# Two layers of a graph network: the node passes' row statistics and second sums, per tile

## The diff under test

The moments are made by one aggregate instruction per tile, which leaves mean and variance, in place of four instructions per step with three drains among and ahead of them; root and shift read its result. The second sum of layer 1 is made per tile, one tile behind the evacuation, in place of one instruction per step. Each per-tile sum has a drain ahead of it.

```diff
-        s.halves = sb("halves", [P, SL, B, 2])
-        s.gap = sb("gap", [P, SL, B])
-        s.m2 = sb("m2", [P, SL, B])
+        s.mv = sb("mv", [P, SL, B, 2])
...
-            act.activation(s.std[:, k, 0:t], s.m2[:, k, 0:t], ACT.Sqrt, bias=s.T.eps[:, 0:1],
-                           scale=1.0 / s.S.IN).then_inc(s.rooted, 1)
+            act.activation(s.std[:, k, 0:t], s.mv[:, k, 0:t, 1], ACT.Sqrt, bias=s.T.eps[:, 0:1]).then_inc(s.rooted, 1)
...
         def moments_of(step):
-            k, t = step % SL, s.tiles(step)
-            stats, gap, halves = s.stats[:, k, 0:t, :], s.gap[:, k, 0:t], s.halves[:, k, 0:t, :]
-            v.drain()
-            v.tensor_tensor(gap, stats[:, :, 1], stats[:, :, 4], ALU.subtract)
-            v.tensor_tensor(halves, stats[:, :, 1:3], stats[:, :, 4:6], ALU.add)
-            v.drain()
-            v.scalar_tensor_tensor(out=gap, in0=gap, scalar=IN / 4.0, in1=gap, op0=ALU.mult, op1=ALU.mult)
-            v.drain()
-            v.tensor_tensor(s.m2[:, k, 0:t], halves[:, :, 1], gap, ALU.add).then_inc(s.moments, 1)
+            v.drain()
+            for t in range(s.tiles(step)):
+                mm = v.bn_aggr(s.mv[:, step % SL, t, :], s.stats[:, step % SL, t, :])
+            mm.then_inc(s.moments, 1)
...
-            v.scalar_tensor_tensor(out=s.norm_by[:, k, 1, 0:t], in0=s.halves[:, k, 0:t, 0], scalar=-0.5,
+            v.scalar_tensor_tensor(out=s.norm_by[:, k, 1, 0:t], in0=s.mv[:, k, 0:t, 0], scalar=-1.0,
...
-        def add_rows(step):
-            at = s.at(step, SL)
-            v.drain()
-            v.tensor_tensor(s.bt[:, at, :], s.bt[:, at, :], s.ht[:, at, :], ALU.add).then_inc(s.evacuated, s.tiles(step))
+        def add_rows(n):
+            v.drain()
+            v.tensor_tensor(s.bt[:, s.spot(n), :], s.bt[:, s.spot(n), :], s.ht[:, s.spot(n), :],
+                            ALU.add).then_inc(s.evacuated, 1)
...
-            if n and n % B == 0:
-                add_rows(step - 1)
+            if n:
+                add_rows(n - 1)
```

More of the change, by code:

```diff
@@ L1000, in dve @@
         if s.layer == 1:
-            add_rows(s.steps - 1)
+            add_rows(s.end - 1)
 def node_pass0(nc, S, T, x, logits, hx):
```

## The computation

```python
def _layernorm(x, axis=-1, eps=1e-05):
    m = jnp.mean(x, axis=axis, keepdims=True)
    v = jnp.var(x, axis=axis, keepdims=True)
    return (x - m) / jnp.sqrt(v + eps)

h = jnp.maximum(_layernorm(x), 0.0)
x = x + _L0_gnn_ref(h, edge_index, W0, ...)   # softmax over edges, mean of 8 heads, + bias
h = jnp.maximum(_layernorm(x), 0.0)
x = x + _L1_gnn_ref(h, src, dst, W1, ...)     # softmax over edges, 4 heads, returns its sum + h
```

## The kernel as it stood

| what | value |
|---|---|
| time, median of 3 runs | 3362.73 us (3358.04 to 3364.4) |
| profiled execution, its own time | 3357.59 us |
| profiled execution, span | 3356.0 us |
| busy over the span: TensorE, VectorE, ScalarE, GpSimd | 79%, 81%, 44%, 58% |
| 200 to 410 us (first node pass): TensorE, VectorE busy | 197.02, 186.38 of 210 us |
| 1000 to 1200 us (second node pass): TensorE, VectorE busy | 170.68, 173.93 of 200 us |
| second sum, layer 1, 128x1280 | 1493 ns, 78 times |
| smallest operations of the moments, 700 to 1150 us | 163 to 168 ns each |
| statistics' aggregate as the first edge pass has it, 128x2<-128x6 | 182 ns (median) |
| time from the start of one step's moments to the next evacuation's start at 904.93 us | 0.65 us |

### Profiler output for the unedited kernel

One profiled execution on the slowest core, in us unless ns is written; L12 is line 12 of the kernel. 1 busy time (PEld: TensorE's weight loads), 2 busy tenths in 40 slices (PEclk: granted clock), 3 DMA queues, 4 the chain that ended last, 5 costly groups with the idle time before them and its releaser, 6 DMA issues. The chain is left out here.

```text
span 3356.0 us, 55924 instructions
## 1 busy us (share of the span) xinstructions
PE 2653.7 (79%) x11735; PEld 2009.0 (60%) x11735; DVE 2712.3 (81%) x7084; ACT 1483.0 (44%) x3893; POOL 1961.0 (58%) x1885
## 2 busy tenths in 40 slices
PE   0059999978888871999999999999999963666663
PEld 0047777756666661877777777777777751332231
DVE  7688999868888886788877877878877857988885
ACT  0057777767777770333333333333333322443431
POOL 0044444457777752666666656666666655777775
PEclk9999999989999995999999999999999986887776
DMA  1158888778888871444444444444444454555554
GB/s 64 45 214 321 333 326 330 302 250 289 286 284 284 286 261 65 127 130 128 129 131 131 129 126 131 131 129 127 131 131 129 127 134 151 207 197 210 196 204 101
DMA packets 252645, 621.65 MB, mean 185 GB/s; under 512 B 55644, under 2 KB 160287, under 8 KB 241672
## 3 DMA queue, kind: packets, MB, share of 16 engines
q1 hardware_dynamic: 169784, 423.82, 34.3%
q0 software_dynamic: 82640, 195.60, 22.2%
HBM read 278.27 MB, written 366.47 MB: 192 GB/s over the span
## 5 line engine op out<-in xcount | busy, mean ns | idle before, releaser
L917 PE MATMUL psum<-r,n_hT 128*128 128x272 f32 (+1 forms) x3128 | 863.4, 399 | 104.4 <-ACT n_hT L877 96.3
L1722 DVE SCALAR_TENSOR_TENSOR e_out<-psum,e_wts,e_out 128x256 f32<-128x256 f32 x1372 | 658.3, 480 | 168.9 <-issue 102.7
L1514 PE MATMUL psum<-w_high,e_high 128*128 128x512 f32 x1568 | 688.4, 439 | 0.9 <-DVE e_low L1673 0.9
L917 PEld LDWEIGHTS psum<-r,n_hT 128*128 128x128 f32 x3128 | 542.4, 194 | 192.0 <-ACT n_hT L877 125.3
L1514 PE MATMUL psum<-w_high,e_low 128*128 128x512 f32 x1568 | 619.7, 395 | 0.0
L1514 PE MATMUL psum<-w_low,e_high 128*128 128x512 f32 x1568 | 618.2, 394 | 0.0
L852 POOL TENSOR_TENSOR n_h_base<-n_x,bias_b 128x1280 f32<-128x1280 f32 (+1 forms) x79 | 227.2, 2879 | 337.9 <-DMA hx<-n_h_base 247.3
L1429 POOL DMA_INDIRECT heads<-e_fx,e_heads_at x196 | 197.0, 1005 | 337.8 <-DVE e_fx L1695 285.6
L1514 PEld LDWEIGHTS psum<-w_high,e_low 128*128 128x128 f32 x1568 | 295.2, 188 | 68.3
L877 ACT ACTIVATE n_hT<-psum 128x256 f32<-128x256 f32 x782 | 299.9, 383 | 63.4 <-PE psum L909 58.0
L1514 PEld LDWEIGHTS psum<-w_low,e_high 128*128 128x128 f32 x1568 | 297.3, 190 | 48.9
(11 more groups left out here) (435 smaller groups left out, 5198.5 us busy)
## 6 DMA issues: line engine op xcount, KB each, us to landing
hx<-n_h_base SPq DMA_DIRECT2D x78, 1280.0 KB, 5.6
f<-n_out SPq DMA_DIRECT2D x78, 660.0 KB
n_x<-in_x_dram SPq DMA_DIRECT2D x78, 640.0 KB, 4.1
n_x<-hx SPq DMA_DIRECT2D x78, 640.0 KB, 5.6
out_dram<-n_base SPq DMA_DIRECT2D x78, 640.0 KB
ulist<-e_fx SPq DMA_DIRECT2D x28, 896.0 KB, 4.0
flist<-e_fx SPq DMA_DIRECT2D x28, 896.0 KB, 4.4
ulist<-e_h POOLq DMA_DIRECT2D x28, 896.0 KB, 7.3
```

Of the source, the lines that this page charges most:

```text
L917: mm = nc.tensor.matmul(s.bank(n), s.hT[:, n % TURNS, k, :], s.R[:, k, :], start=k == 0, stop=k == KC - 1)
L1514: mm = nc.tensor.matmul(T.psum[:, u, :], d[:, k % 2, c, :], w[:, c, u * BANK:(u + 1) * BANK], start=c == 0 and n == 0, stop=c == KC - 1 an ...
L1722: mm = v.scalar_tensor_tensor(out=mine, in0=T.psum[:, h // PER, (h % PER) * S.C0:(h % PER + 1) * S.C0], scalar=w[:, h:h + 1], in1=mine, op ...
```

## Forecast, written ahead of the run

The prediction took TensorE as nearly full in the first node pass and VectorE as the bound in the second. 47 us more less 15 us made 32 us more: 3393 us, 8 times in 10 between 3348 and 3430.

## On the chip

The changed kernel takes 3327.21 us (median of 4 runs, 3325.81 to 3332.82), against 3362.36 us beside it: a ratio of 0.99, 95% interval 0.9883 to 0.9917, so 35 us faster. The forecast was 3393 us, slower.

What follows compares the result with a forecast made beforehand.

Steps and rivals of the forecast that it cites:

- That the first operation of the moments waits for GpSimd and the aggregate escapes: First node pass: the variance's first operation, 2.37 us against 0.17, seems to wait for GpSimd's bias sum; an aggregate may escape.
- In the first pass at most 20 us come back, 15 taken: First node pass: TensorE's wait, 12.8 us in 300, over some 470 us caps the gain at 20 us; 15 taken.
- In the second pass VectorE is the bound, and the per-tile sums cost 1.05 us a step more: Second node pass: VectorE idles only some 0.5 of 7.0 us a step; sums go from 1.6 to 2.65 us.
- The aggregates save 0.1 us a step: Second node pass: five overlapped aggregates of 0.18 us cost about what four small operations did, say 0.1 us less.
- The step grows by 0.45 to 0.95 us, 0.6 taken, 47 us in all: Second node pass: 0.95 us net dearer, up to 0.5 us idle may go; 0.6 us over 78 steps gives 47 us.
- The strongest way to the other side: Drains hide in waits, second pass's smaller bubbles pay for per-tile sums, first pass gives its full 20 us: 3343 us.

## Review

### Why the prediction was wrong

It forecast 3393 us, the sum of 15 us off in the first node pass and 47 us on in the second (with 3362.7 us before, that sum makes 3395). Measured were 3327 us: 40 us off in the first pass and 6 us on in the second. Both terms had the right sign and the wrong size. The second pass's 47 us, a step said to grow by 0.6 us that grew by 0.08, accounts for some 41 us of the miss, and the first pass's 15 us for some 25.

The main cause of the gain is in the first pass. GpSimd adds the bias there with one instruction of 2.9 us a step, and while it runs VectorE's small operations with two SBUF operands are held: the first one of the moments took 1.24 us in the mean, where it takes 0.17 us in the second pass, with no bias sum beside it. Of these operations 69 started inside a bias sum: 66 ended 0.02 to 0.03 us after that sum did, and the other three had started in its last 0.05 us. The aggregate has one SBUF operand and takes 0.15 to 0.19 us throughout, also the 358 times that it started inside a bias sum. The pass fell from 497.9 to 458.1 us. With one such subtraction put back ahead of the aggregates, its result unused, it took 1.52 us in the mean, the pass 484.0 us, and the kernel 3358 us in place of 3327 us. With GpSimd's sum cut into five on the kernel before, the pass fell by 17.7 us with VectorE's program untouched. The second pass cost only 6 us of that gain: the dearer sums cost some 0.9 us a step there, shorter moments gave back 0.28 and VectorE's idle time 0.5.

The Trainium skill, in "SBUF — State Buffer", section "Who interferes with whom", states that a VectorE instruction with two SBUF inputs contends with a GpSimd instruction that reads SBUF, and that one with at most one SBUF input doesn't, outside the two-port modes. By that rule the aggregate goes free and the subtraction does not; the traces agree, with 0.15 to 0.19 us against 1.52 us.

Step by step:

- **That the first operation of the moments waits for GpSimd and the aggregate escapes: right**, though it had been read from one pair of ends, 307.93 us for the operation and 307.91 us for the bias sum.
- **In the first pass at most 20 us come back, 15 taken: too small, the first mis-sized term.** The ceiling was TensorE's waits for ScalarE, 12.8 us in 300. It missed two things. From first statistic to first evacuation, where GpSimd's sums run back to back and four operations in turn are held, 11 us went, and the forecast had no row from there. And in the steady part 29 us went, though the wait lines promised 20. TensorE's idle time there, 19.2 of 400 us before and 1.0 after, scaled to the whole part, gives 22 of the 29; the others went out of its busy time, which was 195 ns a matmul before and 190 after. Over 400 us it did 8% more matmuls for 5% more busy time. Here the work done in a stretch measured the stall better than idle time did.
- **In the second pass VectorE is the bound, and the per-tile sums cost 1.05 us a step more: nearly right.** With the per-tile sums alone the pass grew by 29.2 us, 0.37 us a step; with 0.5 us of idle time used up that is 0.87 us of work. The changed trace has 0.50 us per tile where 0.53 was estimated.
- **The aggregates save 0.1 us a step: wrong.** Five take 0.45 us, and two drains and their gaps go as well: from the start of the last statistic to the next evacuation it is 0.86 us in place of 1.14. With the aggregate alone the second pass lost 20.9 us, 0.27 us a step.
- **The step grows by 0.45 to 0.95 us, 0.6 taken, 47 us in all: the second mis-sized term, and the larger one.** 0.9 us for the sums, less 0.28 for the moments, less 0.5 of idle time makes 0.1 us; measured were 6.4 us in 78 steps, 0.08 us. The idle time went entirely (VectorE waits 1.2 us in 450 for ScalarE, 31.5 before). The lower end of 0.45 us had allowed for this; it was too high by 0.15 us for the sums and 0.18 us for the moments, and 0.6 stood above it besides.
- **The strongest way to the other side** (the second pass's idle time pays for the per-tile sums and the first pass gives 20 us, 3343 us) came in its outline, with twice the gain in the first pass; it was given too little weight. That the drains would hide in waits did not come: the per-tile sums alone made the kernel 33 us slower. It took the shorter moments, which that way did not count, to bring the second pass out nearly even.

One thing that neither the forecast nor the theory behind the runs had seen: the second sum holds GpSimd too. With the aggregate alone both node passes got shorter, 61.7 us in sum, and the kernel stayed at 3356 us, because the second sum, 1.49 us in one piece, held one of GpSimd's gathers by 1.1 us in most steps, and the scores came 53.8 us after VectorE had nothing else to do. With the sum per tile the same gathers average 1.04 us in place of 1.18 and end at 1190 us, ahead of the node pass at 1221 us. So the per-tile sums, which alone made the kernel 33 us slower (3393.6 us), are worth 29 us on top of the aggregate.

The 5.0 us more in the rest are no sure effect of the change. The code of that stage is the same in all runs, and with only the per-tile sums or only GpSimd's sum in five pieces changed it took 2110.1 and 2105.6 us, against 2101.2 in the profiled run of before; the cause of that spread is not known.

### What to carry to other kernels

Small VectorE operations with two SBUF operands, on the path to another engine, should not share a stretch with a long GpSimd sum like this one of 2.9 us: replace them with one that reads a single SBUF operand, or cut GpSimd's instruction up so that the longest hold fits the slack behind it. Two edits that cost and gain alone need not add: look which chain ends the stage once the one that set its length is shortened, GpSimd's gathers here. And where an engine idles for a part of each step, dearer work on it first eats the idle time; count that part in full before counting loss.

### What the runs showed of the hardware

The hold works both ways. GpSimd's bias sum held VectorE's small operations with two SBUF operands: in the kernel before 66 of the 69 first operations of the moments that started inside one ended 0.02 to 0.03 us after it (the other three had started in its last 0.05 us), and the one subtraction put back ahead of the aggregates did the same all 72 times. VectorE's sum of two SBUF operands held GpSimd's indirect gathers, from 1.00 to 2.14 us when the gather started 0.23 us into a sum of 1.49 us; some 0.87 us of the gather were left when the sum ended. The gathers did not hold VectorE in turn: in the second pass of the kernel before, with GpSimd busy for 326.86 of the 430 us from 720 to 1150 us, the second sums of 128x1280 took 1.49 to 1.51 us and the small operations of the moments 0.17 us at most.

The Trainium skill, "SBUF — State Buffer", section "Who interferes with whom", states that in a probe tensor_tensor did not stall a DMA, and infers that it takes only the read side of what VectorE shares with GpSimd, while making a DMA's descriptors needs the write side. The trace shows otherwise for an indirect gather, with a stall of the whole rest of the sum. Such a gather also reads its list of rows from SBUF; which of its accesses waits is not shown.

A hold can lock two engines in step. With the aggregate alone three free gathers and a held one made 6.34 us, the node pass's step was 6.35 us, and so most steps held a gather at the same place (53 of 392 gathers took 2.0 us or more). Before, the step was 6.63 us, and five gathers of 1.30 us filled it but for 0.13 us, so that the hold took only those 0.13 us. How much a hold costs hung here on what the step leaves over after whole gathers.
